# Rounded attention: a third score quarter exponentiated head by head on ScalarE, and a new order of VectorE's steps

## The edit

Quarter 1 now goes the short way too: VectorE takes its negated peaks and no longer subtracts, and ScalarE exponentiates it head by head out of PSUM with the sum accumulated. VectorE's sum of exponentials covers quarter 0 alone. Score 3 shares its bank with quarter 1, and so waits for quarter 1's exponentials instead of for VectorE. In VectorE's order the first quarter's peaks and subtraction stand ahead of the rounding of the next sequence's x, and the statistics of the residual sum stand ahead of quarter 3's peaks.

```diff
--- before.py
+++ after.py
@@ -1621,7 +1621,7 @@
         pe_x, act_x, pe_q, act_q = (c.sem("ra_" + n) for n in ("pe_x", "act_x", "pe_q", "act_q"))
         QUARTERS = 2 * DC
         pe_s, act_exp = c.sem("ra_pe_s"), c.sem("ra_act_exp")
-        PEAKED, SOFT = (2, 4, 5, 6), 8
+        PEAKED, SOFT = (2, 3, 4, 5), 7
         dve_soft = c.sem("ra_dve_soft")
         pe_p, act_p = c.sem("ra_pe_p"), c.sem("ra_act_p")
         pe_pv, act_o, pe_rows, dve_rows = (c.sem("ra_" + n) for n in ("pe_pv", "act_o", "pe_rows", "dve_rows"))
@@ -1670,8 +1670,10 @@
                     if n == 0:
                         eng.wait_ge(act_q, a.count(1, 1))
                         eng.wait_ge(pool_diag, a.count(3, 2))
-                    if t:
-                        eng.wait_ge(dve_soft, a.count(SOFT, PEAKED[j]))
+                    if n == DC:
+                        eng.wait_ge(dve_soft, a.count(SOFT, PEAKED[0]))
+                    elif n > DC:
+                        eng.wait_ge(act_exp, a.count(QUARTERS, n - DC + 1))
                     elif a.past(1):
                         eng.wait_ge(act_exp, a.back(1).count(QUARTERS, DC + j + 1))
                     eng.matmul(bank_s[j][:, :], q_t[:, j, t * P:(t + 1) * P],
@@ -1800,7 +1802,7 @@
                     t, j = divmod(n, DC)
                     eng.wait_ge(dve_soft, a.count(SOFT, PEAKED[n]))
                     part = probs[a.par][:, t, HB * j:HB * (j + 1), :]
-                    if not t:
+                    if not n:
                         last = eng.activation(part, part, ACT.Exp)
                     else:
                         if a.past(1):
@@ -1872,7 +1874,7 @@
                             eng.wait_ge(dve_soft, a.back(1).count(SOFT, SOFT))
                     eng.wait_ge(pe_s, a.count(QUARTERS, n + 1))
                     scores = bank_s[j][:, :].rearrange("p (h k) -> p h k", k=CTX)
-                    if t:
+                    if n:
                         if a.past(1):
                             eng.wait_ge(act_exp, a.back(1).count(QUARTERS, n + 1))
                         eng.tensor_reduce(peak[:, t, heads], scores, AX.X, ALU.max, negate=True).then_inc(dve_soft, chain.one())
@@ -1885,9 +1887,9 @@
                                       peak[:, t, heads].unsqueeze(2).broadcast_to([P, HB, CTX]), ALU.subtract).then_inc(dve_soft, chain.one())
 
                 def add_up(a, t):
-                    eng.wait_ge(act_exp, a.count(QUARTERS, DC * t + DC))
+                    eng.wait_ge(act_exp, a.count(QUARTERS, QUARTERS if t else 1))
                     if not t:
-                        eng.tensor_reduce(total[:, t, :], probs[a.par][:, t, :, :], AX.X, ALU.add).then_inc(dve_soft, chain.one())
+                        eng.tensor_reduce(total[:, t, 0:HB], probs[a.par][:, t, 0:HB, :], AX.X, ALU.add).then_inc(dve_soft, chain.one())
                     else:
                         eng.wait_ge(dve_soft, chain.so_far())
                         if a.past(2):
@@ -1948,20 +1950,19 @@
                 def main(n, a, b, z):
                     if z:
                         round_o(z)
+                    if a:
+                        less_peak(a, 0)
                     if n:
                         round_x(n)
                     if a:
-                        less_peak(a, 0)
                         less_peak(a, 1)
                         less_peak(a, 2)
                     if z:
                         add(z)
-                    if a:
-                        less_peak(a, 3)
-                    if z:
                         stats(z)
                         aggregate(z)
                     if a:
+                        less_peak(a, 3)
                         add_up(a, 0)
                     if z:
                         normalise(z)
```

## The computation

```python
def _qdq(x):
    s = jnp.maximum(jnp.max(jnp.abs(x), axis=-1, keepdims=True) / 127.0, 1e-08)
    return jnp.clip(jnp.round(x / s), -127.0, 127.0) * s
...
q = _qdq(x) @ _qdq(wq).T + bq          # x: (8, 256, 256)
kv = cond @ wkv.T + bkv                # cond: (8, 64, 256)
k, v = jnp.split(kv, 2, axis=-1)       # 16 heads of 16 features each
...
attn = jax.nn.softmax(jnp.einsum('bnhd,bmhd->bhnm', q, k) * scale, axis=-1)
o = jnp.einsum('bhnm,bmhd->bnhd', attn, v).reshape(B, N, C)
out = _qdq(o) @ _qdq(wp).T + bp
...
x = _layernorm(x + out, axis=-1)
```

## The kernel as it stood

| | before |
|---|---|
| time, median of 3 runs | 1040.06 us (1039.03 to 1043.6) |
| profiled execution, its own time | 1043.78 us |
| its span | 1042.0 us |
| PE busy | 889.3 us (85%) |
| DVE busy | 607.2 us (58%) |
| ACT busy | 404.2 us (39%) |
| POOL busy | 345.4 us (33%) |

### Profiler output for the unedited kernel

The page is one execution under the profiler, slowest core; times in us unless marked ns, Lnnn a source line. Parts: engine busy times, 40 slices in busy tenths (PEclk is TensorE's granted clock), DMA queues, the critical chain, the costliest instruction groups (busy, mean ns, idle before and its releaser), DMA issues. The chain is left out here.

```text
span 1042.0 us, 15458 instructions
## 1 busy us (share of the span) xinstructions
PE 889.3 (85%) x4720; PEld 669.7 (64%) x4720; DVE 607.2 (58%) x1474; ACT 404.2 (39%) x1116; POOL 345.4 (33%) x416
## 2 busy tenths in 40 slices
PE   7748899978997989999999899578887699999930
PEld 6524556646775878888888588435545387777720
DVE  4746799962443775566772267558876492332335
ACT  3324566652332422333331022167766133333322
POOL 7501122231111222222220011434442157777734
PEclk9977999998998999999999899789999699999975
DMA  7753333007000000000000500000101221333334
GB/s 262 223 145 104 100 91 93 12 2 308 1 1 1 1 1 1 1 1 1 0 0 1 221 33 1 1 0 21 41 21 41 88 115 31 102 103 102 103 119 161
DMA packets 35352, 69.10 MB, mean 66 GB/s; under 512 B 4369, under 2 KB 27281, under 8 KB 34385
## 3 DMA queue, kind: packets, MB, share of 16 engines
q1 hardware_dynamic: 29744, 55.76, 15.6%
q0 software_dynamic: 5536, 12.46, 3.8%
HBM read 49.33 MB, written 18.74 MB: 65 GB/s over the span
## 5 line engine op out<-in xcount | busy, mean ns | idle before, releaser
L1129 PE MATMUL ff_u<-XT,pack 128*128 128x256 f32 (+1 forms) x640 | 141.0, 379 | 0.8 <-PEq L1005 0.8
L1129 PEld LDWEIGHTS ff_u<-XT,pack 128*128 128x128 f32 x640 | 120.8, 190 | 17.3 <-issue 0.9
L680 DVE TENSOR_REDUCE at_neg_max<-at_row 128x2 f32<-128x512 f32 x128 | 84.7, 677 | 33.4 <-PE at_row L508 33.0
L238 POOL TENSOR_SCALAR n_spread<-n_moments 128x2 f32<-128x2 f32 x40 | 8.9, 224 | 256.2 <-DVE n_moments L212 255.5
L1184 ACT ACTIVATE ff_act<-ff_u 128x256 f32<-128x256 f32 (+1 forms) x80 | 33.2, 426 | 149.1 <-PE ff_u L1129 149.0
L626 ACT ACTIVATE at_probs<-at_col 128x512 f32<-128x512 f32 x128 | 69.5, 595 | 50.9 <-PE at_col L523 50.8
L1152 PE MATMUL ff_y<-pack,ff_hidden 128*128 128x256 f32 x368 | 82.8, 385 | 2.9 <-DVE ff_hidden L1318 2.9
L1152 PEld LDWEIGHTS ff_y<-pack,ff_hidden 128*128 128x128 f32 x368 | 70.4, 193 | 13.2 <-DVE ff_hidden L1318 3.7
L2362 PE MATMUL mx<-pack,ex_x_t 128*128 x188 | 63.7, 461 | 0.6 <-ACT ex_x_t L2422 0.6
L1311 DVE TENSOR_TENSOR ff_hidden<-ff_act,ff_u 128x256 f32<-128x256 f32 x64 | 26.5, 417 | 57.0 <-ACT ff_act L1184 57.0
L777 POOL DMA_DIRECT2D qs<-at_turned_max x32 | 17.3, 545 | 125.3 <-ACT at_turned_max L649 125.3
(11 more groups left out here) (312 smaller groups left out, 2004.3 us busy)
## 6 DMA issues: line engine op xcount, KB each, us to landing
pack<-in_pack SPq DMA_DIRECT2D x1, 6424.0 KB, 18.0
pack<-in_pack SPq DMA_DIRECT2D x1, 4352.0 KB, 14.2
rows<-X SPq DMA_DIRECT2D x16, 256.0 KB, 2.3
m_down<-in_pack SPq DMA_DIRECT2D x1, 4096.0 KB, 12.4
pack<-expert_out SPq DMA_DIRECT2D x8, 512.0 KB, 3.9
parts_q<-ph_parts_q SPq DMA_DIRECT2D x8, 384.0 KB, 2.8
parts_k<-ph_parts_k SPq DMA_DIRECT2D x8, 384.0 KB, 3.6
qs<-parts_q SPq DMA_DIRECT2D x16, 192.0 KB
```

The source lines that it names most:

```text
L680: eng.tensor_reduce(neg_max[:, t, G * g + 2 * pair:G * g + 2 * pair + 2], bank_row[:, 2 * pair:2 * pair + 2, :], AX.X, ALU.max, negate=Tru ...
L1129: last = eng.matmul(bank_u[slot(b, u)][:, w, :], weights[:, i, col:col + P], c.XT[:, bass.ds(i * B * S + S * b.n, S)], start=i == 0, stop= ...
```

## Measured

New time over old: 1.0162, so slower.

The changed kernel takes 1058.14 us (median of 4 runs, 1054.64 to 1058.97) against 1040.43 us before (1039.03 to 1043.6): a ratio of 1.0162, 95% interval 1.0144 to 1.018. It is slower by about 17.7 us. Each median of this text counts every execution of its kernel, also one far longer execution in each of three kernels (2312.37 us with the gaps filled, 1367.53 with the rounding behind the second peak, 1057.1 with GpSimd's deviations first as well), without which the medians are 1051.39, 1052.53 and 1038.57; the ratios leave it out.

A forecast was written before the change was run, and what follows sets the result against it. VectorE's queue bound full rounds before (16.2 us), ScalarE's loop after (16.4 to 16.7). Four full intervals losing about 0.4 us each, starting ones 1 to 3 each, the last 1.4: together about +7, so 1047 us, likely 1041 to 1053.

The forecast's parts named there:

- Direction: Whole kernel: slower by over 0.5% given 0.68, within 0.5% 0.22, faster by over 0.5% 0.10.
- What sets the full rounds before: Full rounds of the kernel before: VectorE's queue sets the 16.20 us; the loop through ScalarE has about 1.2 us of slack.
- The full intervals: Distances between first peaks in full rounds: 16.4 to 16.7 us against 16.2, four of them losing about 0.4 each.
- the last interval: Interval in which no next x is left to round: loses about 1.4 us.
- ScalarE's loop: From first peak through rounding, second peak, three quarters by heads on ScalarE, copies and score: 16.4 to 16.7 us.
- VectorE's freed time turns into waiting: VectorE, per round: about 1.3 us taken off its work becomes waiting for score 0.
- The first intervals: Intervals at the start, without the older tiles' rounding and so shorter: lose 1 to 3 us each.
- The way to the other side: ScalarE's loop keeps its slack, VectorE's 1.3 us come off each of some six rounds: about 1032 us.

## Looking back

### Why the prediction was wrong

The main cause: the two parts of the change lengthen one and the same chain, and only together do they cost much. VectorE's first peak, then the rounding of the next x (2.1 us, new there), the second peak, eight small exponentials (2.3 us where one of 0.63 us was), and only then score 3, which shares the bank. With VectorE's new order alone the kernel took 1044.27 us, with quarter 1 by heads alone 1043.91 (the kernel before took 1040.93 beside them), with both 1058.14 against 1040.43. With everything kept but quarter 1's eight activations made one, it took 1040.49, and with the rounding behind the second peak instead, the first two intervals between first peaks fell from 18.39 and 18.35 us to 14.69 and 16.07. So each of the two links was shortened alone, and each time most of the loss of the first two intervals went.

Point by point:

- **Direction: right.** It said slower, 1047 us, range 1041 to 1053; it was 1058.14. The size of the loss was 17.7 us, not 7.
- **What sets the full rounds before: right only in part.** It said that VectorE's queue sets the 16.20 us. But VectorE waits there as well, 2.6 us in a full round of the kernel before: for the output projection, for score 3 and for GpSimd.

```profile
745.25 0.69 DVE L197 TENSOR_TENSOR n_sum<-ra_oy,ra_residual 128x512 f32<-128x512 f32 x1 [1.02 <-PE ra_oy L1721]
747.27 0.69 DVE L1878 TENSOR_REDUCE ra_peak_s<-ra_s 128x8 f32<-128x512 f32 x1 [1.33 <-PE ra_s L1677]
...
750.35 0.74 DVE L224 TENSOR_SCALAR n_rows<-n_sum,n_moments,n_rstd 128x256 f32<-128x256 f32 x2 [0.25 <-POOL n_rstd L242]
```

VectorE works without a wait only from these normalised rows at 750.35 to the next first peak at 757.09; from that peak and its subtraction the way goes on through TensorE (score 2, output projection, router, score 3, products with v) and GpSimd back to the normalised rows. The subtraction and the half sum that the change takes off stand outside of it, ahead of steps that then wait longer.

- **The full intervals: right in size, in part by luck.** It said 16.4 to 16.7 us against 16.2, and 1.4 us more in the last interval. Measured: 16.70, and 16.70 against 15.24 in the last, 1.46 more. It counted four such full intervals; the trace has three, and the third interval, 15.12 us before, is one of those at the start. Its reason was incomplete too. It named ScalarE's loop as the one that ends last. In the trace a second chain hangs on score 3 as well (products with v, GpSimd's diagonal, reciprocal deviation, normalised rows, transposes, projection), and in a round of 18.29 us ScalarE had x ready at 733.62 while the projection began behind the transposes at 733.95. In a full round ScalarE had x ready at 750.44 and the projection began at 750.66, so the two chains end nearly together and the sum came out right.
- **VectorE's freed time turns into waiting: right.** Its busy time fell by 12.4 us over the kernel, and it waits 1.07 us for score 0 in each full round.
- **The first intervals: the step that failed.** The prediction gave them "1 to 3 us each", of which its total of 7 us has room for about 4 in all. Measured: 3.25, 4.52 and 3.17, together 10.9. The term was mis-sized twice. The interval between sequences 1 and 2 was only 13.83 us before, so the new chain, which doesn't care whether older sequences are there, had more to lose than a look at the full rounds shows. And the sum took every matmul at what it takes in the full rounds. In these rounds the router and output products that fill TensorE's wait are not there yet, or not both: it stood idle 3.7, 4.1 and 2.4 us before score 3, the granted clock of the intervals fell to 0.66, 0.81 and 0.91 from 0.80, 1.00 and 1.00, and score 3 then took 2.08 us instead of 1.13, the products with v behind it 1.94 and 1.67 instead of 1.07. These durations stand in the chain. With 14 extra matmuls in the gaps, whose results nothing reads, the kernel took 1051.5 us, 6.6 less, and the three intervals were 4.4 us shorter, the last two being then 16.54 and 16.72.
- **The way to the other side did not come.** It had VectorE's 1.3 us off each round, 1032 us. With quarter 1 by heads alone the full rounds stayed at 16.18 us although VectorE had that time free: it waited 0.62 us for score 2, which it had not before, and 0.78 us for GpSimd's deviations, 0.25 before. With VectorE's new order alone, which frees none of its time but takes the rounding of x out of the way from the normalised rows to the first peak, they fell to 15.69.

Of the 13.9 us between the first peaks of sequences 0 and 7 the filled gaps gave back 4.4 us. So the clock's part is at least 4.4, as the first interval was still at 0.84 with them, and the longer waits are at most 9.6. Moving the rounding of x behind the second peak took the first two intervals to 14.69 and 16.07 us (15.14 and 13.83 in the kernel before), but the kernel took 1052.93 us, since GpSimd starts 6.1 us of work at the end of that rounding and VectorE waited 2.9 us for the end of it. With GpSimd's deviations ahead of its diagonals as well, it took 1039.26 us.

The Trainium skill, in "TensorE: Matmul & The Clock Gate", section "What's actually happening", says that TensorE's array is at 1.2 GHz by default and that activity releases it to 2.4 GHz, nothing in between. The trace agrees: score 3 took 1.12 to 1.13 us at the high level and 2.07 to 2.08 at the low one, and the intervals whose mean granted clock is 0.66 to 0.91 hold matmuls of both durations. A few lie between, as score 3 with 1.84 us where quarter 1 was one activation; that the level changed in the middle of it is likely, and not shown.

What stays open: the medians differ by 17.7 us and the profiled spans by 15.1, 13.9 of them net between the first peaks of sequences 0 and 7. The profiled execution of the kernel before took 1043.78 us, more than any other of its executions (median 1040.43), so the profiled spans show less of the difference than the medians. The rest lies in stages that the change doesn't touch: over the kernels of this study the part ahead of the first peak varies by 3 us and the part behind the last by 5. Open is also how much of the loss goes on from score 3 through ScalarE and how much through GpSimd: the changed kernel with only GpSimd's deviations ahead of its diagonals was not run.

### What to carry to other kernels

Price a change in a pipelined loop in its fill rounds too: there the work of older items doesn't hide a longer chain, and TensorE's idle time can bring the low clock with it, so that the matmuls behind the gap must be taken at their duration there (here 2.08 us instead of 1.13). Two changes that lengthen the same chain between two engines need not cost the sum of each alone (3.3 and 3.0 us alone, 17.7 together), so look for the link they share before adding. And before a step moves in one engine's order, list all engines that start from it: here a rounding on VectorE started 6.1 us of GpSimd's work, on which the transposes and the projection hung.

### What the runs showed of the hardware

- Extra matmuls made the kernel faster: 14 of them, put into gaps of 2.4 to 4.1 us, took it from 1058.14 to 1051.5 us. The granted clock of the second interval rose from 0.81 to 1.00.
- With the rounding of x behind the second peak the clock also fell after waits of little over 2 us: with TensorE waiting 2.16 us for the normalised rows the projection took 2.99 us, and after 2.45 us in the interval before it 3.44, against 1.89. Not each time: behind waits of 2.15 and 2.14 us in two others of these five intervals the projection kept 1.89 us, and the intervals 16.29.
- Eight exponentials of 64 columns with their sums follow each other every 0.29 us, 2.31 us for what one of 512 columns does in 0.63.
